# MLPs fused with their normalisation, and ternary MLPs as three bf16 parts

### Which function is being tuned?

```python
# L0_attn, its second half: a fp32 MLP after a layer norm with gain and bias
a = a + fc2(gelu(fc1(layernorm(a) * g + b) + b1)) + b2;  h = h + a
# L0_ffn: ternary weights (values -1, 0, 1 after a threshold of half the mean |W|), relu
h = h + tern(W2, 1e-5) @ relu(tern(W1, 1e-5) @ layernorm(h) + b1) + b2
# L1_ffn: ternary weights, gelu, a layer norm over the 1024 hidden values
h = h + tern(Wproj, 1e-6) @ (layernorm(gelu(tern(Wfc, 1e-6) @ layernorm(h))) * g + b)
# L2_ffn: 8 experts of 512 rows each
y = gate * (gelu(x @ W1[e] + b1[e]) @ W2[e] + b2[e])
```

### What does the change do?

Four things change. `normed_mlp` puts the normalisation of a group and the MLP in one stage: a stream of 32 steps, one hidden block each, in which the product down runs 8 steps behind the product up and the next group is normalised in between; it also loads the weights of a later ternary layer and turns them into bf16 ternary values. For `L0_ffn` and `L1_ffn` (`split`), ternary weights are bf16, and each moving fp32 block is taken apart into three bf16 blocks (high, middle, low), which TensorE multiplies one after the other into the same bank. `absmean_ffn` becomes such a stream too: its hidden normalisation runs with products of its own, pairs are added by GpSimd, and the division by the deviation is done on the output, with the bias as a product of `W_proj` and a vector. In `experts`, the bias row is loaded to all partitions and DVE adds it on the way out of the bank, before the gate. And a stage's GpSimd clears the previous stage's semaphores at the end of its program.

```diff
@@ -47,19 +47,20 @@
         self.own = list(self.sems.values())
         self.blk = ExitStack()
         self.block = self.blk.enter_context(nc.Block())
-        before = k.before
+        return self
+    def __getitem__(self, name):
+        return self.sems[name]
+    def __exit__(self, *e):
+        before = self.k.before
 
         @self.block.gpsimd
         def _(pool):
             if before is not None:
                 for s in before.own:
                     pool.sem_clear(s)
-        return self
-    def __getitem__(self, name):
-        return self.sems[name]
-    def __exit__(self, *e):
         self.blk.__exit__(*e)
...
+def split_buffers(k):
+    bf = lambda ap: ap.rearrange("p c t -> p (c t)").bitcast(BF16)
+    x = bf(k.a[:])[:, 0:12 * G].rearrange("p (u i c n) -> p u i c n", u=2, i=3, c=CC)
+    hid = bf(k.d[:]).rearrange("p (i m n) -> p i m n", i=2, m=8)
+    low = bf(k.c[:])[:, 8 * G:16 * G].rearrange("p (m n) -> p m n", m=8)
+    return x, [hid[:, 0], hid[:, 1], low]
+def normed_mlp(k, src, w1, w2, b1, act, finish, gain=None, bias=None, split=False, coming=None, raw=None, turned=None, eps=None):
...
+            @s.block.sync
+            def _(sp):
+                if raw is not None:
+                    sp.dma_start(raw, coming).then_inc(s["raw_in"], 16)
+                    sp.wait_ge(s["raw_in"], 16)
+            @s.block.tensor
+            def _(pe):
+                def raise_(n):
+                    g, m = n // HC, n % HC
+                    if n >= 2:
+                        pe.wait_ge(s["hidden_ready"], n - 1)
+                    if m == 0:
+                        pe.wait_ge(s["x_low"] if split else s["normed"], g + 1 if split else per * (g + 1))
                     for c in range(CC):
+                        for i in range(3 if split else 1):
+                            moving = xs[:, g % 2, i, c] if split else at(x, g)[:, c]
+                            mm = nc.tensor.matmul(up[n % 2], w1[:, c, m * P:(m + 1) * P], moving, start=c == 0 and i == 0,
+                                                  stop=c == CC - 1 and (i == 2 or not split))
                     mm.then_inc(s["up_ready"], 1)
+                def lower(n):
+                    g, h = n // HC, n % HC
+                    if h == 0 and g >= 2:
+                        pe.wait_ge(s["finished"], CC * (g - 1))
+                    pe.wait_ge(s["low"] if split else s["hidden_ready"], n + 1)
                     for m in range(CC):
+                        for i in range(3 if split else 1):
+                            moving = hs[i][:, h] if split else hid[:, h]
+                            mm = nc.tensor.matmul(down(g, m), w2[:, h, m * P:(m + 1) * P], moving, start=h == 0 and i == 0,
+                                                  stop=h == HC - 1 and (i == 2 or not split))
+                    mm.then_inc(s["consumed"], 1)
+                norm.mean(pe, 0, at(x, 0)), norm.var(pe, 0)
+                for n in range(NSTEP + HC):
+                    g, m = n // HC, n % HC
+                    if g + 1 < NG and m == 1:
+                        norm.mean(pe, g + 1, at(x, g + 1))
+                    if g + 1 < NG and m == 3:
+                        norm.var(pe, g + 1)
+                    if n < NSTEP:
+                        raise_(n)
+                    if n >= HC:
+                        lower(n - HC)
+                    if tern and n == NSTEP - HC + 2:
+                        pe.wait_ge(s["centred"], CC * NG)
+                        tern.spread(pe, norm.mean_bank)
...
+                def hidden(n):
+                    m = n % HC
+                    a.wait_ge(s["up_ready"], n + 1)
+                    if n >= HC:
+                        if split:
+                            a.wait_ge(s["rest_ready"], n - HC + 1)
+                        else:
+                            a.wait_ge(s["consumed"], n - HC + 1)
+                    nc.scalar.activation(hid[:, m], up[n % 2], act, bias=b1[:, m:m + 1]).then_inc(s["hidden_ready"], 1)
+                def high(n):
+                    a.wait_ge(s["hidden_ready"], n + 1)
+                    if n >= HC:
+                        a.wait_ge(s["consumed"], n - HC + 1)
+                    nc.scalar.activation(hs[0][:, n % HC], hid[:, n % HC], ACT.Copy).then_inc(s["high"], 1)
+                def middle(n):
+                    a.wait_ge(s["rest_ready"], n + 1)
+                    nc.scalar.activation(hs[1][:, n % HC], rest[:, n % 3], ACT.Copy).then_inc(s["middle"], 1)
+                def x_high(g):
+                    a.wait_ge(s["normed"], per * (g + 1))
+                    if g >= 2:
+                        a.wait_ge(s["up_ready"], HC * (g - 1))
+                    nc.scalar.activation(xs[:, g % 2, 0], at(x, g), ACT.Copy).then_inc(s["x_high"], 1)
+                def x_middle(g):
+                    a.wait_ge(s["x_rest"], g + 1)
+                    nc.scalar.activation(xs[:, g % 2, 1], at(x, g), ACT.Copy).then_inc(s["x_middle"], 1)
...
+                for n in range(NSTEP + 2):
+                    g, m = n // HC, n % HC
+                    if n < NSTEP:
+                        hidden(n)
+                    if split and 0 <= n - 1 < NSTEP:
+                        high(n - 1)
+                    if split and 0 <= n - 2 < NSTEP:
+                        middle(n - 2)
+                    if g + 1 < NG:
+                        if m == 1:
+                            norm.square(a, g + 1, at(x, g + 1))
+                        if m == 3:
+                            norm.root(a, g + 1, load=not split)
+                        if m == 4 and split:
+                            x_high(g + 1)
+                        if m == 5 and split:
+                            x_middle(g + 1)
...
+                def rests(n):
+                    dve.wait_ge(s["high"], n + 1)
+                    if n >= 3:
+                        dve.wait_ge(s["low"], n - 2)
+                    nc.vector.tensor_tensor(rest[:, n % 3], hid[:, n % HC], hs[0][:, n % HC], ALU.subtract).then_inc(s["rest_ready"], 1)
+                def low(n):
+                    dve.wait_ge(s["middle"], n + 1)
+                    nc.vector.tensor_tensor(hs[2][:, n % HC], rest[:, n % 3], hs[1][:, n % HC], ALU.subtract).then_inc(s["low"], 1)
...
+                        if n == HC - 1:
+                            dve.wait_ge(s["raw_in"], 16)
+                            tern.sums(dve)
+                        if n == NSTEP - 4:
+                            tern.thresholds(dve, norm.mean_bank)
+                        if n in (NSTEP - 2, NSTEP):
+                            tern.below(dve, (n - NSTEP + 2) // 2)
+                        if n in (NSTEP + 2, NSTEP + 4):
+                            tern.finish(dve, (n - NSTEP - 2) // 2)
+                ready(NG - 1)
...
-        layernorm(k, a, x, gain=k.vec("L0_attn_norm2_g"), bias=k.vec("L0_attn_norm2_b"))
         def finish(p, m, g, st):
 
             st.after(nc.vector.scalar_tensor_tensor(groups(a[:, m], g), p, k.vec("L0_attn_fc2_b", m), groups(a[:, m], g), ALU.add, ALU.add))
             return nc.vector.tensor_tensor(groups(h[:, m], g), groups(h[:, m], g), groups(a[:, m], g), ALU.add)
-        mlp(k, x, W["fc1"], W["fc2"], k.vec("L0_attn_fc1_b"), ACT.Gelu, finish)
+        normed_mlp(k, a, W["fc1"], W["fc2"], k.vec("L0_attn_fc1_b"), ACT.Gelu, finish, gain=k.vec("L0_attn_norm2_g"), bias=k.vec("L0_attn_norm2_b"),
+                   coming=k.io["L0_ffn"], raw=wide(k.b), turned=first_ternary(k), eps=1e-5)
...
+def bitnet_ffn(k):
 
     nc, h = k.nc, k.h
-    W = k.weights(w, "L0_ffn")
-    layernorm(k, h, k.x)
-    ternary(k, [(k.flat(w, "L0_ffn", "W1"), k.flat(w, "L0_ffn", "W1")), (k.flat(w, "L0_ffn", "W2"), k.flat(w, "L0_ffn", "W2"))], 1e-5)
-    mlp(k, k.x, W["W1"], W["W2"], k.vec("L0_ffn_b1"), ACT.Relu, lambda p, m, g, st:
-        nc.vector.scalar_tensor_tensor(groups(h[:, m], g), p, k.vec("L0_ffn_b2", m), groups(h[:, m], g), ALU.add, ALU.add))
+    W = ternary_weights(k, first_ternary(k), "L0_ffn")
+    normed_mlp(k, h, W["W1"], W["W2"], k.vec("L0_ffn_b1"), ACT.Relu, lambda p, m, g, st:
+               nc.vector.scalar_tensor_tensor(groups(h[:, m], g), p, k.vec("L0_ffn_b2", m), groups(h[:, m], g), ALU.add, ALU.add),
+               split=True, coming=k.io["L1_ffn"], raw=wide(k.b), turned=k.tern[:], eps=1e-6)
...
+    NSTEP, MEAN, LOWER, VAR = NG * HC, 9, 12, 20
...
+                def hidden_mean(g):
+                    if g:
+                        pe.wait_ge(s["minus_ready"], g)
+                    else:
+                        pe.wait_ge(s["centred"], CC * NG)
+                    for i in range(4):
+                        pe.wait_ge(s["hidden_paired"], 4 * g + i + 1)
+                        mm = nc.tensor.matmul(norm.mean_bank, k.const("avg"), pairs[:, i], start=i == 0, stop=i == 3)
+                    mm.then_inc(s["hidden_mean"], 1)
...
+                for n in range(NSTEP + LOWER):
+                    q, r = n // HC, n % HC
```

(152 more changed lines are left out.)

313 lines of the change are left out of this document (229 added, 84 removed).

### Where does the old version spend its time?

The page is one execution under the profiler, slowest core; times in us unless marked ns, Lnnn a source line. Parts: engine busy times, 40 slices in busy tenths (PEclk is TensorE's granted clock), DMA queues, the critical chain, the costliest instruction groups (busy, mean ns, idle before and its releaser), DMA issues. The chain is left out here.

```text
span 2652.6 us, 26557 instructions
## 1 busy us (share of the span) xinstructions
PE 2022.0 (76%) x7846; PEld 1094.4 (41%) x7870; DVE 1360.5 (51%) x2176; ACT 1161.5 (44%) x2783; POOL 598.5 (23%) x464
## 2 busy tenths in 40 slices
PE   5683997997898978787780999936276899896577
PEld 3252443433333434343450566523133555554155
DVE  4356213034435379457842111057958888887434
ACT  3562322244342368326730111124757777775323
POOL 1010000011000232222205011100007888780000
PEclk8897997999898999899985999966558999997787
DMA  2000000000002100000003122120003110100200
GB/s 93 0 0 0 0 1 31 0 16 32 0 0 85 75 1 1 0 0 1 1 1 128 72 100 96 48 93 1 0 3 75 52 53 30 46 1 1 82 1 32
DMA packets 22356, 83.12 MB, mean 31 GB/s; under 512 B 3807, under 2 KB 6376, under 8 KB 17784
## 3 DMA queue, kind: packets, MB, share of 16 engines
q1 hardware_dynamic: 18312, 69.36, 7.5%
q0 software_dynamic: 3072, 8.46, 0.9%
q10 hardware_dynamic: 866, 3.95, 0.4%
HBM read 62.54 MB, written 19.22 MB: 31 GB/s over the span
## 5 line engine op out<-in xcount | busy, mean ns | idle before, releaser
L2296 PE MATMUL banks<-dbl,consts 128*128 128x512 f32 x512 | 243.6, 599 | 2.1 <-ACT a L2347 1.2
L1525 ACT ACTIVATE hid<-banks,neg 128x128 f32<-128x128 f32 x512 | 179.8, 379 | 84.8 <-DVE neg L1549 65.8
L2396 DVE TENSOR_TENSOR_SCAN hid<-banks,hid 128x1024 f32<-128x1024 f32 x86 | 196.6, 2286 | 22.2 <-ACT banks L2330 14.8
L2340 ACT ACTIVATE dbl<-banks,dbn 128x256 f32<-128x256 f32 x384 | 154.6, 477 | 85.7 <-PE banks L2287 85.6
L1830 ACT ACTIVATE hid<-banks,vecs 128x512 f32<-128x512 f32 x64 | 44.0, 687 | 199.7 <-PE banks L1799 199.7
L2287 PE MATMUL banks<-consts,hid 128*128 128x128 f32 x688 | 100.1, 281 | 41.0 <-DVE hid L2396 23.6
L377 PE MATMUL banks<-x,weights 128*128 x256 | 115.0, 609 | 10.4 <-ACTq L389 5.6
L2287 PEld LDWEIGHTS banks<-consts,hid 128*128 128x128 f32 x688 | 81.0, 144 | 95.0 <-DVE hid L2396 52.1
L1810 PE MATMUL banks<-w,hid 128*128 128x256 f32 x512 | 119.1, 386 | 0.0
L394 ACT ACTIVATE hid<-banks,vecs 128x512 f32<-128x512 f32 x64 | 44.0, 687 | 164.9 <-PE banks L377 164.9
L2296 PEld LDWEIGHTS banks<-dbl,consts 128*128 128x128 f32 x512 | 88.5, 193 | 66.5 <-issue 62.7
(11 more groups left out here) (457 smaller groups left out, 4368.2 us busy)
## 6 DMA issues: line engine op xcount, KB each, us to landing
w<-in_moe SPq DMA_DIRECT2D x16, 1024.0 KB
x<-b_rows SPq DMA_DIRECT2D x32, 256.0 KB, 3.1
c<-rows_in SPq DMA_DIRECT2D x8, 520.0 KB, 8.3
weights<-in_L_ffn SPq DMA_DIRECT2D x1, 4104.0 KB, 12.6
weights<-in_L_ffn SPq DMA_DIRECT2D x2, 2048.0 KB, 8.1
rows_in<-c SPq DMA_DIRECT2D x2, 2048.0 KB, 9.7
rows_back<-c SPq DMA_DIRECT2D x2, 2048.0 KB, 18.3
scale<-b_rows SPq DMA_DIRECT2D x16, 256.0 KB, 3.1
```

The costliest lines, as they stand in the source:

```text
L1525: ins = nc.scalar.activation(e[:, c, h * N:(h + 1) * N], src[:, h], ACT.Exp, bias=neg[:, c, h:h + 1], accum_out=tot[:, c, h:h + 1])
L2296: mm = nc.tensor.matmul(yT[a], k.const("ident"), zT[i % 2][:, 2 * a:2 * a + 2].rearrange("p b m -> p (b m)"), start=n == 0, stop=n == ST - 1)
L2340: ins = nc.scalar.activation(zT[i % 2][:, b], hT[u][:, t * C:(t + 1) * C], ACT.Copy, scale=dbn[:, g * BG + b, ST + n:ST + n + 1])
L2396: v.tensor_tensor_scan(fold(h), fold(dA[i % 2]), fold(h), 0.0, ALU.mult, ALU.add).then_inc(s["scanned"], 1)
```

### What were the times without the change?

| | |
|---|---|
| time, median of 3 runs | 2658.87 us (2656.12 to 2660.46) |
| the profiled execution | 2654.36 us, its span 2652.6 us |
| busy | PE 2022.0 us (76%), DVE 1360.5 (51%), ACT 1161.5 (44%), POOL 598.5 (23%) |
| `L0_attn`, norm and MLP, 262 to 394 us | PE 124.05, ACT 38.13, DVE 22.48, granted clock 0.97 |
| `L0_ffn`, 394 to 546 us | PE 126.78, ACT 34.31, DVE 30.71, clock 0.91 |
| `L1_ffn`, 642 to 849 us | PE 173.20, DVE 95.33, ACT 71.89, POOL 5.51, clock 0.92 |
| experts and what surrounds them, 1440 to 1760 us | PE 271.73, POOL 46.78, DVE 45.50, ACT 51.20, clock 0.91 |
| ACT, activation of 128x512 out of a bank (L394) | 687 ns |
| ACT, square of 128x512 (L193) | 624 ns |
| DVE, 128x512 two-operand operation with a bank (L263) | 684 ns |
| DVE, 128x512 two-operand operation between buffers (L1350) | 800 ns |
| POOL, addition of two 128x512 (L183) | 1264 ns |
| ACT table load (L187) | 1283 ns |

### What happened to the run time?

The edit saved 2.5% of the run time.

The changed kernel takes 2591.62 us (median of 4 runs, 2588.26 to 2598.74), the kernel before 2659.66 us on the same chip: a ratio of 0.975, 95% interval 0.9726 to 0.9775, so 68 us less. The profiled execution took 2588.94 us and spans 2587.1 us.

A forecast was written before the change was run, and what follows sets the result against it. TensorE was taken to bound all four places. Gains of 1 us (first MLP), 28 (second), 45 (third), 20 (experts) and 2 (semaphores) sum to 96 us: 2563 us, 8 in 10 between 2532 and 2602.

The forecast's parts named there:

- TensorE bounds the four places: All four places: TensorE busy 124 of 132 us in first MLP, 127 of 152 second, 173 of 207 third, gapless in experts.
- Three bf16 parts cost a quarter less than fp32: Split products of 512 columns: three bf16 parts at 0.21 us each cost 0.64 us, where fp32 takes 0.86 us.
- Second MLP: 150 us to 120, 28 gained: Second MLP: start 20 us, eight ScalarE-paced steps 20, 24 PE steps of 2.9, last eight 10; 2 us lost to joints.
- First MLP: 1 us gained: First MLP: norm of three groups enters the stream (about 8 us of PE), wait before first product shrinks about as much.
- Third MLP: 204 us to 158, 45 gained: Third MLP: start 20 us, ten steps 23, 23 PE steps of 3.4 us, twelve last steps 29, end 8.
- Experts: 20 us gained: Experts: bias product holds PE 0.63 us, 32 times; DVE's 0.7 us addition lies beside PE but for the last expert.
- Semaphores: 2 us: Stage openings: semaphores cleared later free GpSimd sooner where it opens a stage, gaining 2 us.
- The way to the other side: Split blocks: unoverlapped chain of about 3.5 us makes each of 64 steps over 5 us, kernel near 2690; slower: 0.03.

### Why was the prediction right in its direction and range, and wrong in one large term?

The kernel became 68 us faster; the forecast was 96 (2563 us, with 2591.62 inside the range of 2532 to 2602). **The gain has three sources that the runs show: about 27 us in the second MLP, half of it from fusing the normalisation and the ternary conversion with it, half from multiplying three bf16 parts in place of fp32; 23 us in the experts, whose bias products no longer hold TensorE; and some 4 us ahead of the stages' first work, where semaphores cleared late let it begin sooner. The third MLP, which was to give the largest part, gave only 9 us, above all because GpSimd's new work holds up DVE: with that work cut to a sliver the stage took 29.6 us less.** That the total still lay in the range, 10 us from its edge, is in part luck: the third MLP missed by 36 us, and the stretches outside the four places came out 8 us better than forecast, most of it in two long stretches that vary as much between kernels with the same code. Point by point:

- **TensorE bounds the four places.** Right for the first two MLPs and the experts, wrong for the third MLP after the change, where it is busy 73 of 88 us in the steady part and 35 of 56 at the end.
- **Three bf16 parts cost a quarter less than fp32.** Right. In the changed kernel six bf16 records of 512 columns take 1.30 us to the start of what follows (456.44 to 457.74 us), 0.216 us each, so 0.65 us for three against 0.86. The Trainium skill ("FP8 and Floating Point Precision", section "TensorE Precision Notes") counts four passes through the array for true fp32; the rates here agree, as 0.86 us is four times 0.216.
- **Second MLP: 150 us to 120, 28 gained.** Right: 147.8 to 120.4 us between the same norm products, 27.4 gained. The first product of the MLP comes 15.2 us after the first of the norm, where it came 31.9 us after it. With the MLP fused but in fp32, the stage took 134.1 us.
- **First MLP: 1 us gained.** Wrong by 5 us: it lost 4.3. The wait before its first product shrank by 7.2 us (18.1 to 11.0), but the stretch of its products grew by 12.2: 7.7 for the 18 records of norm products that moved in, and 4.5 for what was left out of the sum, mostly a wait of 2.0 us for ScalarE, which changes its table twice (1.28 us each) early in the stream, and the clock behind that wait. After the 2.0 us without a product the granted clock was 0.58 in the next 3 us, near the lower level of 1.2 GHz, and the next twelve records took 6.95 us where the pace of 0.429 us a record (13.73 us for 32) gives 5.15. (The first records of the stream ran near that level too, but so did those of the kernel before: 1.65 us lost after, 1.5 before.) The end of the stage gave back 0.7.
- **Third MLP: 204 us to 158, 45 gained** (the difference is 46). This is the step that failed: 195.2 us, 9.1 gained. The sum gave TensorE 3.4 us a step and let DVE, ScalarE and GpSimd run beside it at 2.4 to 2.7 us, with the durations that they had when GpSimd was idle; it said that they would disturb TensorE, and put that at nothing. In the kernel before, GpSimd was busy 5.5 of 207 us here; now it is busy 100. With GpSimd at work, DVE's centring of a hidden block takes 1.06 us in the mean instead of 0.68, its high part (the first of the three bf16 parts) 0.87 instead of 0.48, and the rest (what the high part leaves) 1.24 instead of 0.75. DVE's operations wait for most of the GpSimd operation beside them. When GpSimd's hidden operations were cut to 8 columns, with every wait left in place, these durations went back and the stage took 165.6 us. So 29.6 of the 37 us (195.2 less 158) by which the term was off are GpSimd's work. The remaining 8 or so lie in the first ten steps and the start (51.6 us, forecast 43), where GpSimd plays no part: with GpSimd's operations cut to 8 columns it took the same 51.6 us. Five table loads of ScalarE (1.28 us each), products that wait for a split group, and a granted clock of 0.77 stand in that stretch; how much each costs was not separated. With only the pair sums cut to 8 columns, and the low part (the last of the three bf16 parts, which GpSimd makes) in full, the stage took 175.8 us. So it is GpSimd's occupation, and not the length of the low part, that counts most. In that run DVE's operations on hidden blocks became 20 us shorter in total and the stage 19.4 us; the time that low parts spent behind pair sums in GpSimd's queue fell by 6.5 us, and how much of the 19.4 us that is was not separated. With the low part given to DVE instead, the stage took 207.2 us: DVE's work grew by only 3.5 us in total, but TensorE waited longer for the low part.
- **Experts: 20 us gained.** Right, a little more: 22.9. The bias product was priced at the 0.63 us until the next product's start; without it 128 rows take 3.48 instead of 4.28 us. The addition on DVE costs nothing visible. With the bias product put back alone, this stretch took 24.4 us more.
- **Semaphores: 2 us.** Too small. With only the clears put back at the start, the kernel took 2607.97 us, 16.4 more, of which 10.0 show as idle time ahead of the first norm products of ten stages. Behind stages with 23, 29 and 33 semaphores the norm began 1.63, 2.06 and 2.34 us later: about 0.07 us each. Against the kernel before, in which several of these stages have fewer semaphores, the idle time fell by 4.4 us at nine of the ten starts; at the tenth, behind the third MLP, it grew from 3.94 to 6.99 us, as the end of that stage is another one now. The stretches outside the four places fell by 10.4 us, but 7.6 of them lie in the two long ones, in which kernels with the same code differ by 3.2 and 5.3 us; what the clears gave there stays open.
- **The way to the other side** (the split as an undivided chain of 3.5 us a block) did not come about: in the second MLP, ScalarE and DVE overlap the blocks, and TensorE is busy 99 of 120 us.

### What carries over to other kernels?

Before giving GpSimd a share of elementwise work beside a busy DVE, price those DVE operations that overlap it with most of GpSimd's duration added (0.69 us became 1.64 to 1.76 us beside operations of 1.27), and give GpSimd as little as possible there. Moving its work back to DVE is no sure cure: here it cost 12 us. Fusing a norm and a weight conversion with the products behind them pays by the wait that it removes, less the norm products that move into the stream and any new wait in it: the second MLP gained 13.7 us by it, the first lost 4.3. A product with one row of contraction is not cheap: one of 256 columns cost 0.72 to 0.76 us, and 128 rows of contraction take 0.43 us for as many. So a bias is better added on the way out of the bank, where DVE has the time.

### What had not been expected of the hardware

- DVE and GpSimd hold each other up by most of an operation: 0.69 us became 1.64 for an addition of two 128x512 fp32 tensors, 0.48 became 1.37 to 1.49 for a multiplication by a column, while an operation with one input in a bank stayed at 0.68. GpSimd's own additions grew from 1.26 to 1.72 us.
- Clearing a semaphore on GpSimd takes about 0.07 us (1.63 us for 23, 2.06 for 29, 2.34 for 33), which is visible ahead of a stage's first work.
- A product of one row (1x128 by 1x256, fp32) delayed the products behind it by 0.72 to 0.76 us (22.9 and 24.4 us over 32), more than the 0.43 us for which 256 fp32 columns hold TensorE otherwise.
